# Softplus as one ScalarE function, and feed-forward layer 1 on unsplit four-byte operands

**Profile.** The page is one execution under the profiler, slowest core; times in us unless marked ns, Lnnn a source line. Parts: engine busy times, 40 slices in busy tenths (PEclk is TensorE's granted clock), DMA queues, the critical chain, the costliest instruction groups (busy, mean ns, idle before and its releaser), DMA issues. The chain is left out here.

```text
span 1462.6 us, 11575 instructions
## 1 busy us (share of the span) xinstructions
PE 1139.3 (78%) x3072; PEld 540.5 (37%) x3072; DVE 1288.6 (88%) x1761; ACT 794.8 (54%) x1364; POOL 1033.1 (71%) x470
## 2 busy tenths in 40 slices
PE   2989975369787777877979778796886777697996
PEld 2555542123242243333324324232432322454643
DVE  5797895389989999998998999999899899799777
ACT  1544434766646756765566675566576334254443
POOL 1242320598998899899799899989989998234131
PEclk8999996699999998989899898899999999899998
DMA  5000000244434434433444443444343453000001
GB/s 187 0 1 0 0 1 0 103 144 144 148 119 139 144 115 164 147 125 124 135 144 144 146 144 116 144 146 144 116 145 144 144 172 101 1 1 1 29 29 58
DMA packets 46945, 146.53 MB, mean 100 GB/s; under 512 B 4448, under 2 KB 13280, under 8 KB 46880
## 3 DMA queue, kind: packets, MB, share of 16 engines
q1 hardware_dynamic: 46384, 144.96, 29.4%
q10 hardware_dynamic: 496, 0.82, 0.2%
HBM read 141.05 MB, written 4.72 MB: 100 GB/s over the span
## 5 line engine op out<-in xcount | busy, mean ns | idle before, releaser
L968 POOL TENSOR_TENSOR m_u<-m_dx,m_brow 128x1024 f32<-128x1024 f32 x256 | 597.8, 2355 | 18.5 <-DVE m_a_bank L1064 18.4
L1219 PE MATMUL m_y_bank<-m_hc,ident 128*128 128x512 f32 x704 | 379.1, 670 | 170.2 <-DVE m_hc L1076 170.0
L847 ACT ACTIVATE m_a_bank<-m_delta,m_negA 128x512 f32<-128x512 f32 x512 | 334.1, 683 | 167.3 <-DVE m_hc L1076 125.6
L188 POOL TENSOR_TENSOR f_state_lo<-f_state,f_state_hi 128x512 fp32r<-128x512 f32 (+1 forms) x64 | 122.5, 1926 | 249.3 <-DVE f_state_hi L202 249.3
L1219 PEld LDWEIGHTS m_y_bank<-m_hc,ident 128*128 128x128 f32 x704 | 138.1, 211 | 403.6 <-DVE m_hc L1076 272.2
L1064 DVE TENSOR_TENSOR_SCAN m_a_bank<-m_a_bank,m_carry,m_u 128x512 f32<-128x512 f32 x176 | 216.0, 1272 | 10.5 <-POOL m_u L968 9.5
L1076 DVE TENSOR_TENSOR m_hc<-m_a_bank,m_crow 128x512 f32<-128x512 f32 x352 | 223.1, 675 | 0.0
L980 POOL TENSOR_TENSOR m_hc_pool<-m_hid,m_crow 128x1024 f32<-128x1024 f32 x80 | 188.4, 2354 | 44.0 <-DVE m_hid L1064 44.0
L1064 DVE TENSOR_TENSOR_SCAN m_a_bank<-m_a_bank,m_u 128x512 f32<-128x512 f32 x176 | 205.4, 1213 | 11.3 <-POOL m_u L968 10.1
L1219 PE MATMUL m_y_bank<-m_hc_pool,ident 128*128 128x512 f32 x320 | 151.7, 596 | 0.4 <-POOL m_hc_pool L980 0.4
L496 ACT ACTIVATE f_h<-f_bank,w 128x512 f32<-128x512 f32 x96 | 66.1, 688 | 91.5 <-PE f_bank L385 91.4
(11 more groups left out here) (131 smaller groups left out, 1573.3 us busy)
## 6 DMA issues: line engine op xcount, KB each, us to landing
m_brow<-bc_rows SPq DMA_DIRECT2D x128, 512.0 KB, 4.8
m_crow<-bc_rows SPq DMA_DIRECT2D x128, 512.0 KB, 4.0
x_tok<-x_in SPq DMA_DIRECT2D x4, 1024.0 KB, 8.5
out<-x_tok SPq DMA_DIRECT2D x3, 1024.0 KB, 4.4
w<-w_in SPq DMA_DIRECT2D x1, 1024.0 KB, 11.5
out<-x_tok SPq DMA_DIRECT2D x2, 512.0 KB, 3.0
w<-w_in SPq DMA_DIRECT2D x1, 750.0 KB, 10.4
w<-w_in ACTq DMA_DIRECT2D x1, 512.0 KB, 5.7
```

What stands on the lines that cost most here:

```text
L188: nc.gpsimd.tensor_tensor(state_lo[:, :, cs], state[:, :, cs], state_hi[:, :, cs].bitcast(F32), ALU.subtract).then_inc(split, 1)
L847: nc.scalar.activation(a_bank[K % 2][:, j, :], delta[:, i % 2, c, :], ACT.Exp, scale=negA[:, c, n:n + 1]).then_inc(S["a"], 1)
L968: nc.gpsimd.tensor_tensor(u[:, K % U_RING, :, :], dx[:, i % 2, 2 * q:2 * q + 2, :], brow[:, K // 2 % ROW_RING, K % 2, :].unsqueeze(1).to_b ...
L1219: op = nc.tensor.matmul(y_bank[:, j, :], ident[:, :], source[:, before % ring, j, :], start=False, stop=K % PASS == POOL_N[-1])
```

**Starting point.**

- median time: 1459.14 us (3 runs, 1458.96 to 1461.54)
- the profiled execution: 1464.46 us, span 1462.6 us
- busy over the span: PE 1139.3 (78%), DVE 1288.6 (88%), ACT 794.8 (54%), POOL 1033.1 (71%)
- 72 to 170 us (feed-forward): PE 88.29, DVE 83.85, ACT 43.90, POOL 33.35 of 98 us, granted clock 0.95
- 370 to 700 us (state-space): PE 258.07, DVE 313.13, ACT 202.68, POOL 309.35 of 330 us, granted clock 0.93
- 1330 to 1463 us (feed-forward): PE 111.11, DVE 103.32, ACT 53.70, POOL 38.00 of 133 us, granted clock 0.92

**Computes.**

```python
def _coupling_net(h, ...):                      # 256 -> 256 -> 128 -> 64 -> 1
    h = _gelu(h @ w1 + b1); h = _gelu(h @ w2 + b2); h = _gelu(h @ w3 + b3)
    return sigmoid(h @ w4 + b4)

# feed-forward: three cycles
for _ in range(3):
    tf = _coupling_net(out, ...)
    combined = 0.7 * gf + 0.3 * tf              # gf: the same kind of net on the mean over the tokens
    coupling = 0.1 + adaptive_range * (combined - 0.5) * 2.0
    out = out + coupling * _twist(out)

# state-space part, 512 channels, 16 states
skip, x = xn @ skip_w.T, xn @ in_w.T
x = silu(conv_b + causal_conv4(x, conv_w))
delta = softplus((x @ wd1.T) @ wd2.T + wd2_b)
Bm, Cm = x @ wB.T, x @ wC.T
def step(h, (xt, dt, bt, ct)):
    h = exp(dt * A) * h + (dt * xt) * bt
    return h, sum_n(h * ct)
y = (ys + W_D * x) * silu(skip)
return resid + y @ out_w.T

x = x + 0.5 * ffn(layernorm(x)); x = x + mamba(layernorm(x)); x = x + 0.5 * ffn(layernorm(x))
```

**Change tried.** The splitting of state and weights goes, and layer 1 multiplies the four-byte tensors directly. Four Relu, Abs, Exp and Identity operations each, four VectorE roundings, one Ln, and four GpSimd operations per segment give way to four Identity operations, which add the bias, and one Softplus over all 2048 columns. The step sizes are then ready earlier, and several places in the tables move.

```diff
-                job = ("in", b, 2 * h + 1) if cycle(s) == 0 else ("update", s - 2, h)
-                pe.wait_ge(split, SPLITS.index(job) + 1)
+                if cycle(s) == 0:
+                    wait_read(pe, ("in", b, 2 * h + 1))
+                else:
+                    pe.wait_ge(updated, updates(s - 2, h))
                 cs = slice(b * SEQ + h * BANK, b * SEQ + (h + 1) * BANK)
-                passes = [(k, wt, st) for k in range(KD)
-                          for wt, st in ((w1_lo, state_hi), (w1_hi, state_lo), (w1_hi, state_hi))]
-                for n, (k, wt, st) in enumerate(passes):
-                    last = nc.tensor.matmul(bank[h * 2 + m][:, :], wt[:, k, m * P:(m + 1) * P], st[:, k, cs],
-                                            start=n == 0, stop=n == len(passes) - 1)
+                for k in range(KD):
+                    last = nc.tensor.matmul(bank[h * 2 + m][:, :], w(w256, W256, "w1", k)[:, m * P:(m + 1) * P],
+                                            state[:, k, cs], start=k == 0, stop=k == KD - 1)
...
-        "skip": ((13, 13), (14, 14), (23, 23), (25, 25)),
-        "dt": ((15,), (17,), (19,), (21,)),
+        "skip": ((9, 9), (10, 10), (19, 19), (20, 20)),
+        "dt": ((15,), (16,), (17,), (18,)),
...
-        "tanh_s": (15, 16, 25, 27),
-        "size": (17, 19, 21, 23),
-        "exp": (18, 20, 22, 24),
-        "ln": (26,),
+        "tanh_s": (12, 12, 21, 22),
+        "step": (17, 18, 19, 20),
+        "softplus": (23,),
         "conv": (6, 7, 8, 9),
-        "gate": (14, 15, 25, 27),
-        "corr": (18, 20, 22, 24),
+        "gate": (12, 12, 20, 21),
         "finish": (1, 17),
-        "log1p": (28, 2),
-        "softplus": (29, 4),
-        "dx": (30, 6),
+        "dx": (26, 28),
...
-                for c in due(k, "size"):
-
+                for c in due(k, "step"):
                     b = work_there((i, "dt", c))
-                    nc.scalar.activation(delta[:, ph, c, :], b, ACT.Relu, bias=col("dt_b", c))
-                    nc.scalar.activation(b, b, ACT.Abs, bias=col("dt_b", c)).then_inc(S["size"], 1)
-                for c in due(k, "exp"):
-                    b = bank_of((i, "dt", c))
-                    act.wait_ge(S["size"], p * KE + c + 1)
-                    nc.scalar.activation(b, b, ACT.Exp, scale=-1.0).then_inc(S["e"], 1)
-                    act.wait_ge(S["e"], p * KE + c + 1)
-                    if c == 2 and p > 0:
-                        act.wait_ge(S["log1p1"], p)
-                    nc.scalar.activation(tmp_u[:, c], b, ACT.Identity, bias=one[:, 0:1]).then_inc(S["u1"], 1)
-                if due(k, "ln"):
-                    act.wait_ge(S["corr"], (p + 1) * KE)
-                    nc.scalar.activation(tmp_u[:, :], tmp_u[:, :], ACT.Ln).then_inc(S["ln"], 1)
+                    nc.scalar.activation(delta[:, ph, c, :], b, ACT.Identity, bias=col("dt_b", c)).then_inc(S["step"], 1)
+                if due(k, "softplus"):
+                    act.wait_ge(S["step"], (p + 1) * KE)
+                    nc.scalar.activation(delta[:, ph], delta[:, ph], ACT.Softplus).then_inc(S["delta"], 1)
...
-            def softplus(p, g, k):
+            def take_in(p, g):
 
                 cs = slice(2 * g, 2 * g + 2)
-                ph = p % 2
-                if g in due(k, "log1p"):
-                    pool.wait_ge(S["ln"], p + 1)
-                    nc.gpsimd.tensor_tensor(dx[:, ph, cs], tmp_u[:, cs], dx[:, ph, cs], ALU.subtract)\
-                        .then_inc(S[f"log1p{g}"], 1)
-                if g in due(k, "softplus"):
-                    pool.wait_ge(S[f"log1p{g}"], p + 1)
-                    nc.gpsimd.tensor_tensor(delta[:, ph, cs], delta[:, ph, cs], dx[:, ph, cs], ALU.add)\
-                        .then_inc(S[f"delta{g}"], 1)
-                if g in due(k, "dx"):
-                    pool.wait_ge(S[f"delta{g}"], p + 1)
-                    nc.gpsimd.tensor_tensor(dx[:, ph, cs], delta[:, ph, cs], x[:, ph, cs], ALU.mult)\
-                        .then_inc(S[f"dx{g}"], 1)
+                pool.wait_ge(S["delta"], p + 1)
+                nc.gpsimd.tensor_tensor(dx[:, p % 2, cs], delta[:, p % 2, cs], x[:, p % 2, cs], ALU.mult)\
+                    .then_inc(S[f"dx{g}"], 1)
...
-            def round_off(i, c):
-
-                p = i + 1
-                dve.wait_ge(S["u1"], p * KE + c + 1)
-                nc.vector.scalar_tensor_tensor(dx[:, p % 2, c, :], tmp_u[:, c, :], -1.0, bank_of((i, "dt", c)),
-                                               ALU.add, ALU.subtract).then_inc(S["corr"], 1)
```

More of the change, by code:

```diff
@@ L119, in ffn @@
         state = sb("state", [P, KD, BATCH * SEQ])
[L120 to L123, removed]
         total = sb("total", [P, KD, BATCH])
@@ L145, in ffn @@
         updated, stored = sem("updated"), sem("stored")
-        w1_split, rounded, split = sem("w1_split"), sem("rounded"), sem("split")
         block = ctx.enter_context(nc.Block())
@@ L168, in updates @@
             return (s * HALVES + h + 1) * 5
[L172 to L189, removed]
         @block.vector
@@ L193, in _ @@
             chain = Chain(dve, base_ready)
[L195 to L202, removed]
             def moments_of(batches):
@@ L292, in measure @@
                     nc.vector.bn_aggr(moments[:, t, :], stats[:, t, :])
[L294 to L301, removed]
             moments_of((0,))
-            if load_sem is None:
-                split_w1()
             invert((0,))
@@ L308, in _ @@
                 normalise(0, t)
[L309 to L312, removed]
             moments_of((1,))
@@ L319, in _ @@
             normalise(1, 3)
-            for t in range(4):
-                round_state("in", 1, t)
+            if load_sem is not None:
+                dve.wait_ge(load_sem["weights"], 48)
             nc.vector.tensor_scalar(half_b4[:, 0:1], w(w128, W128, "b4"), 0.5, None, ALU.mult)
@@ L342, in _ @@
                         update(s - 1, h)
[L343 to L347, removed]
                 if s == 1:
@@ L461, in _ @@
                 pe.wait_ge(load_sem["weights"], 48)
-            pe.wait_ge(w1_split, 2)
             for s in range(STEPS):
@@ L732, in released @@
         return {"turn": ("xn", 2 * p + c + 1), "out": ("out_there", 2 * (i - 1) + c + 1), "in": ("conv", KE * p + c + 1),
-                "xproj": ("proj", p + 1), "dt": ("corr", KE * p + c + 1), "skip": ("gated", KE * i + c + 1)}[kind]
+                "xproj": ("proj", p + 1), "dt": ("step", KE * p + c + 1), "skip": ("gated", KE * i + c + 1)}[kind]
     with ExitStack() as ctx:
@@ L751, in mamba @@
         diag_d = sb("diag_d", [P, KE, P])
-        one = sb("one", [P, 1])
         conv = sb("conv", [P, KE, TAPS + 1])
@@ L758, in mamba @@
         proj = sb("proj", [XROWS, BANK])
-        tmp_u = sb("tmp_u", [P, KE, BANK])
+        tmp_u = sb("tmp_u", [P, 2, BANK])
         delta = sb("delta", [P, 2, KE, BANK])
@@ L778, in mamba @@
             "xn_tok", "xn", "z", "work_done", "acc", "taps", "spill_part", "spill", "conv", "x",
-            "proj", "bc_stored", "tanh_s", "gated", "size", "e", "u1", "corr", "ln",
-            "log1p0", "log1p1", "delta0", "delta1", "dx0", "dx1",
+            "proj", "bc_stored", "tanh_s", "gated", "step", "delta", "dx0", "dx1",
             "brow0", "brow1", "brow2", "crow0", "crow1", "crow2",
@@ L839, in decay @@
                 if n == 0 and j == 0:
-                    act.wait_ge(S[f"delta{c // 2}"], i + 1)
+                    act.wait_ge(S["delta"], i + 1)
                 if K >= 2 and by_pool(K - 2):
@@ L876, in prepare @@
                 for g in due(k, "xn_tok"):
-                    if g == 0 and p > 0:
-                        act.wait_ge(S["log1p0"], p)
                     if g == 0 and p == 0:
@@ L1018, in _ @@
                     out_add(i, g)
[L1019 to L1022, removed]
+                for g in due(k, "dx") if prep(i) else ():
+                    take_in(i + 1, g)
         @block.vector
@@ L1026, in _ @@
             o = W512["conv"][0]
-            nc.vector.tensor_scalar(conv[:, :, :], w512[:, :, o:o + TAPS + 1], 1.0, None, ALU.mult)
-            nc.vector.memset(one[:, :], 1.0).then_inc(S["constants"], 1)
+            nc.vector.tensor_copy(conv[:, :, :], w512[:, :, o:o + TAPS + 1]).then_inc(S["constants"], 1)
             for c in range(KE):
@@ L1147, in _ @@
                         convolve(i, c)
-                    for c in due(k, "corr"):
-                        round_off(i, c)
                 for c in due(k, "gate") if core(i) else ():
```

**Outcome.** Faster: a run takes 3.5% less time than it did.

The kernel took 1409.41 us (median of four runs, 1403.57 to 1410.72) against 1459.05 us before; the ratio is 0.9653, with a 95% interval of 0.9620 to 0.9685. The profiled execution has a span of 1408.7 us, where the one before had 1462.6 us.

A forecast was written before the change was run, and what follows sets the result against it. TensorE was taken to limit the feed-forward parts, VectorE with GpSimd just behind the state-space part. Feed-forward +17 us and state-space -37 us gave about -20 us: 1439 us, range 1418 to 1457.

The forecast's parts named there:

- a loss of 17 us: Feed-forward parts: layer 1's +33 us, less 10 us of waits for the GpSimd split and 6 us of rounding and splitting.
- The state-space part, -37 us forecast: State-space part: dropped VectorE roundings, shorter waits for GpSimd's product and a shorter first preparation together save 37 us.
- The first preparation: State-space part, where nothing overlaps: dropped ScalarE operations and two or three GpSimd operations are exposed, about -12 us.
- four VectorE roundings less in each of seven preparations: Preparations overlapping scans: each drops four VectorE roundings of 674 ns, 2.7 us, 19 us in all.
- waits for GpSimd's product: Scans: GpSimd drops 9.4 us a segment, so these waits, read as 4.2 us, should mostly go: -6 us.
- Softplus with its table load: State-space part, ScalarE: table loads for Ln become loads for Softplus, assumed one for one.
- Layer 1's price: Feed-forward layer 1: four-byte form costs 0.34 us more for each of 96 groups, +33 us, mostly on the path.
- what the split had cost: Feed-forward parts: 10 of 12.7 us of waits for the GpSimd split, plus 6 us rounding and splitting ahead of first groups.
- The strongest way to the other side: Layer 1's 33 us wholly on the path, Softplus stalling scans, only 12 us back: 1480 us; chance of slower 0.07.

**Why the prediction was wrong.**

**The main cause of the outcome.** Forecast were 1439 us, with 1418 to 1457 as the range; the kernel took 1409.4 in place of 1459.1. Two gains came together. The state-space part lost 35 us of its span: 12.1 us before the first scan and 23.0 us in the scans. The feed-forward parts, for which a loss of 17 us was forecast, gained 19 us, because the roundings on VectorE and subtractions on GpSimd that left them had held up VectorE, and TensorE behind it. With the new state-space part alone the kernel took 1428.9 us. With the roundings and subtractions put back into the changed kernel, awaited by no matmul, it took 1434.5 us, and its feed-forward parts were 29 us longer.

**The state-space part, -37 us forecast: near in sum, with -35 measured in the spans and -30 in the medians of the new state-space part alone; partly by luck.** The first preparation was put at -12 us and gave -12.1 as a whole. For the scans -25 us was forecast: -19 for four VectorE roundings less in each of seven preparations, -6 for waits for GpSimd's product. The roundings gave about -17. The waits for GpSimd's product gave -19.5: the 4.2 us that the forecast read were those of one group of scans over half of the segments. Waits for ScalarE's decays, for which no figure was forecast, grew by 14.8 us and took most of that back. Two mis-sized terms thus cancelled. Softplus with its table load costs the same as Ln with its own, 1.91 and 1.28 us, as was assumed.

**Layer 1's price, +33 us forecast: right in kind, a little too large.** Each group of six passes took 1.37 us, each pair of four-byte matmuls 1.71. With six passes on a constant tile, and so with nothing to split, the steps in the middle are 12.3 us, with the four-byte form 13.6. That is 1.3 us a step where 1.36 was forecast, but some steps pay less (0.6 and 0.7 us in the first and last interval), and the whole came to 26 us. The Trainium skill, "FP8 and Floating Point Precision", section "TensorE Precision Notes", gives four passes for a true FP32 product, so eight for a pair; the 1.71 us for these against 1.37 us for six agree.

**The step that failed: what the split had cost, put at 16 us.** It counted 10 us of TensorE's waits for GpSimd's result, 12.7 us in all, and 6 us for the rounding and splitting at the start of the parts. With six passes kept and nothing split per step the feed-forward parts were 45 us shorter than before. Most of that hung on VectorE, which was not looked at, as TensorE alone was taken for the limit: VectorE was busy for 83.85 of 98 us, only 4.4 less than TensorE, and its rows were longer than the same shapes took elsewhere. A product of 128x512 that takes 0.69 us took 2.74 while GpSimd subtracted. In the fourth interval (tanh of step 3 to tanh of step 4) TensorE waited 3.3 and 3.4 us for normalised tiles and worked at 1.2 GHz after each wait. That interval alone gave 9.7 us back in each part, 19 in all; an earlier first tanh gave 5.8 us in the first part and about 2 in the second; the other steps cost 8. The sum is the -19.

**How much of the 45 us is shown.** Put back into the changed kernel, where no matmul awaits them, roundings and subtractions lengthened the feed-forward parts by 29 us. The other 16 us are what is left over. TensorE's 12.7 us of waits for the split belong in there, but no run isolates them.

**What part of it was VectorE's own work and what the standstill.** With the roundings alone put back the kernel took 1415.9 us, with subtractions alone 1415.8, and neither brought the long interval back (14.0 and 14.4 us). With both it was 24.3 and 21.6 us, and the kernel took 25 us more than the changed one. So the long interval came only with both: GpSimd's subtraction holding up VectorE, and roundings standing ahead of the tiles. The subtractions put back alone were shorter than the original ones, at most 2.13 in place of 2.60 us, and so a somewhat weaker test. Putting the tiles ahead of newly arrived columns' roundings in the kernel before took 7 us off (1450.1 beside 1457.3); the wait moved to the split and to the next tiles. That the mechanism behind the stretched rows is the shared port is argued, from the Trainium skill's "SBUF — State Buffer", section "Who interferes with whom", and from the contrast of operands: products with a PSUM operand took 683 ns at most, beside a GpSimd that was busy 94% of the time from 370 to 700 us. No run took the port away alone.

**The strongest way to the other side, 1480 us, didn't come.** It wanted layer 1's whole extra cost on the path, and scans held up by Softplus for as long as the dropped roundings had taken, so that only the first preparation's 12 us came back. Layer 1's cost did lie on the path, TensorE being busy in 49 of 49 us in the middle steps, but against it stood 45 us and not 16 that the splitting had cost. And no scan was held up by more than 0.6 us at a time around a Softplus.

**What to carry to other kernels.**

When an engine's helper work is dropped, read what the engines beside it lose too: compare the duration of rows of one shape within the same kernel, and where the longest are several times the median, look who runs at that moment. Count the price of a slower instruction against a stage that is freed of its waits, and the gain of the freed waits by itself; step-to-step intervals show a single stalled step that busy shares hide.

**What the runs showed that was not expected.**

- A VectorE product with two SBUF operands took 2.72 us in place of 0.69 when it started during a GpSimd subtraction of 2.6 us; the rounding, 0.69 us otherwise, took up to 2.60. GpSimd's own subtraction, of 128x1024, took 2.50 us on average and 2.60 at most.
- Costs of delay were far from additive: 6.5 and 6.4 us alone, 25 us together. In the kernel before, TensorE's waits of 3.3 and 3.4 us were followed by at least 4.7 and 2.8 us at half the clock. The Trainium skill, "TensorE: Matmul & The Clock Gate", "What's actually happening", has 1.2 GHz as the clock after idling; the granted 0.50 agrees.
- The run with both put back had its scans, from the first decay to the last, in 937.5 us, where the changed kernel and the one with the roundings alone had 944.4 and 944.3 us. The code there is the same. Why is open.
